# Dividing the attention's probabilities by their sums: from VectorE to ScalarE

**Profiler page.** The page is one execution under the profiler, slowest core; times in us unless marked ns, Lnnn a source line. Parts: engine busy times, 40 slices in busy tenths (PEclk is TensorE's granted clock), DMA queues, the critical chain, the costliest instruction groups (busy, mean ns, idle before and its releaser), DMA issues. The chain is left out here.

```text
span 10541.9 us, 190652 instructions
## 1 busy us (share of the span) xinstructions
PE 8147.6 (77%) x50752; PEld 4899.8 (46%) x50752; DVE 7486.8 (71%) x17415; ACT 4096.0 (39%) x9503; POOL 4754.9 (45%) x6705
## 2 busy tenths in 40 slices
PE   8888888888888888885577777777777777766783
PEld 4444444444444444443355555555555555554331
DVE  7766777777666777773677777777777777775664
ACT  4444444544444445442233333232323333222445
POOL 2222222222222222222777777777777777772000
PEclk9999999999999999997788888888888888877886
DMA  0000000000000000003777777777777777773105
GB/s 17 14 14 14 14 14 14 1 14 14 14 14 13 14 14 2 14 8 107 237 242 238 243 239 234 240 241 242 241 239 239 239 242 243 233 221 113 72 0 195
DMA packets 373866, 1254.47 MB, mean 119 GB/s; under 512 B 69400, under 2 KB 70936, under 8 KB 358424
## 3 DMA queue, kind: packets, MB, share of 16 engines
q0 software_dynamic: 284672, 950.76, 30.6%
q1 hardware_dynamic: 85640, 265.63, 6.6%
q10 hardware_dynamic: 2448, 25.69, 0.7%
HBM read 1055.68 MB, written 186.12 MB: 118 GB/s over the span
## 5 line engine op out<-in xcount | busy, mean ns | idle before, releaser
L286 POOL DMA_INDIRECT sa_got<-scratch_table,sa_idx x3456 | 3491.1, 1010 | 1156.0 <-issue 976.5
L945 POOL COPY at_kvsel<-at_kv 128x128 f32 x3136 | 1161.0, 371 | 3579.0 <-issue 3242.8
L361 DVE SCALAR_TENSOR_TENSOR sa_got<-sa_got,sa_frac 128x256 f32<-128x256 f32 x3456 | 1467.8, 479 | 837.7 <-DMA sa_got<-scratch_table,sa_idx 746.7
L533 PE MATMUL sa_p_turn<-sa_ident,sa_smp 128*128 128x128 f32 x3536 | 727.3, 324 | 1054.9 <-DVE sa_smp L367 996.0
L689 ACT ACTIVATE sa_samp<-sa_p_turn 128x384 f32<-128x384 f32 (+1 forms) x1200 | 578.8, 486 | 1992.4 <-PE sa_p_turn L533 1990.2
L1260 DVE SCALAR_TENSOR_TENSOR at_oimg<-at_vpad,at_taps,at_oimg (+1 forms) x1584 | 1090.6, 689 | 114.1 <-DVE at_oimg L1248 67.5
L533 PEld LDWEIGHTS sa_p_turn<-sa_ident,sa_smp 128*128 128x128 f32 x3536 | 481.0, 166 | 1276.8 <-issue 1258.5
L367 DVE SCALAR_TENSOR_TENSOR sa_smp<-sa_got,sa_frac 128x128 f32<-128x128 f32 x3456 | 1012.6, 348 | 40.9
L541 PE MATMUL sa_p_conv<-sa_samp,sa_wdcn 128*128 128x256 f32 x3744 | 984.2, 415 | 9.4 <-ACT sa_img L697 9.4
L1404 ACT ACTIVATE at_probT<-at_bank 128x512 f32<-128x512 f32 x784 | 468.1, 597 | 1072.0 <-PE at_bank L1025 1072.0
L1047 PE MATMUL at_bank<-at_vpad,at_diag 128*128 (+1 forms) x2016 | 864.3, 543 | 0.0
(11 more groups left out here) (240 smaller groups left out, 13689.6 us busy)
## 6 DMA issues: line engine op xcount, KB each, us to landing
scratch_table<-sa_trow SPq DMA_DIRECT2D x416, 256.0 KB
sa_got<-scratch_table,sa_idx POOLq DMA_INDIRECT x3456
at_flat<-in_x SPq DMA_DIRECT2D x16, 1568.0 KB, 10.3
scratch_after<-at_oimg SPq DMA_DIRECT2D x16, 1568.0 KB, 7.1
sa_shared<-scratch_after SPq DMA_DIRECT2D x16, 1568.0 KB, 9.9
sa_xin<-scratch_after SPq DMA_DIRECT2D x64, 392.0 KB, 5.6
scratch_after<-sa_img ACTq DMA_DIRECT2D x16, 1568.0 KB, 7.6
qu_xin<-scratch_after SPq DMA_DIRECT2D x16, 1568.0 KB, 6.5
```

The source lines that it names most:

```text
L286: pool.indirect_dma_start(out=got[rows, slot, k, :], out_offset=None, in_=tables[j][:, :], in_offset=bass.IndirectOffsetOnAxis(ap=cells[ro ...
L361: last = dve.scalar_tensor_tensor(out=got[rows, slot, k, 0:2 * C], in0=got[rows, slot, k, 2 * C:4 * C], scalar=parts(tap)[:, 0:1], in1=got ...
L533: last = pe.transpose(p_turn[(j + t + g) % 2][:, k * TP:k * TP + m], smp[0:m, g, k, :], ident[0:m, 0:m])
L945: copy = pool.tensor_copy(kvsel[:, buf(odd, v), :, k, :], kv[:, bass.ds(src, 1), :, :].rearrange("c o t p -> c (o t) p"))
```

**Starting point.**

- median of 3 executions: 10536.73 us (10533.2 to 10546.32)
- the profiled execution's own time: 10543.52 us
- its span: 10541.9 us
- attention phase, roughly the first 18 of 40 slices: about 4740 us
- in the first 4740 us, busy: TensorE: 4109.69 us
- VectorE: 3407.32 us
- ScalarE: 2258.22 us
- GpSimd: 1164.52 us
- one turn from an exponential to the next, in the stretch below: 3.14 us

**Reference program.**

```python
att = jnp.einsum('bpqhd,bpkhd->bphqk', q_pix * SCALE, k_sel)
att = jax.nn.softmax(att, axis=-1)
o = jnp.einsum('bphqk,bpkhd->bpqhd', att, v_sel).reshape(B, P2, W2, C)
...
lepe = _dwconv(v_img, lepe_w, lepe_b).transpose(0, 2, 3, 1)
o = (o + lepe) @ wo_w + wo_b
```

**Change tried.** VectorE keeps the reciprocal of the sums. The two multiplications of the probabilities by it become two activations on ScalarE (a copy with a scale for each partition), called after the copy of turned values; the semaphore that announces divided probabilities is now raised by ScalarE. VectorE waits for that semaphore, two windows back, before it writes the reciprocals.

```diff
--- before.py
+++ after.py
@@ -1163,7 +1163,7 @@
 
         @block.vector
         def _(dve):
-            for n in ("posed tapped x1 dev rn y vpad ysum qkmc lcopy top topidx nb rec pn oc x2 dev2 rn2 z fin".split()):
+            for n in ("posed tapped x1 dev rn y vpad ysum qkmc lcopy top topidx nb rec oc x2 dev2 rn2 z fin".split()):
                 dve.sem_inc(S[n], START)
             dve.wait_ge(S["const"], 144)
             for k in range(9):
@@ -1229,13 +1229,10 @@
                 dve.tensor_reduce(nmax[:, i, :], p_scores[:, i, :, 0:TOPK * WPX], AX.X, ALU.max,
                                   negate=True).then_inc(S["nb"], 1)
 
-            def normalise(n, i):
+            def invert(n, i):
                 dve.wait_ge(S["exp"], at(n + 1))
+                dve.wait_ge(S["pn"], at(n - 1))
                 dve.reciprocal(inv[:, i, :], tot[:, i, :]).then_inc(S["rec"], 1)
-                dve.wait_ge(S["rec"], at(n + 1))
-                for g in range(2):
-                    last = dve.tensor_scalar(prob[:, i, g, :], prob[:, i, g, :], inv[:, i, g:g + 1], None, ALU.mult)
-                last.then_inc(S["pn"], 1)
 
             def sums(r):
                 return oimg[:, bass.ds(r * CPX, CPX)].rearrange("c (r w) -> c r w", w=W)
@@ -1323,7 +1320,7 @@
                         elif not first:
                             outputs(n - 2, r - 1, v - 2 + NWIN, DVE_TAPS * (NCK * b + r))
                         tap(b, r, done, v)
-                        normalise(n, buf(odd, v))
+                        invert(n, buf(odd, v))
                         for k in range(done + 1, end):
                             tap(b, r, k, v)
                     if last:
@@ -1346,7 +1343,7 @@
 
         @block.scalar
         def _(act):
-            for n in ("sq std log log2 kcopy vcopy qc qrow vtc exp ptc sq2 std2 gelu padfree".split()):
+            for n in ("sq std log log2 kcopy vcopy qc qrow vtc exp pn ptc sq2 std2 gelu padfree".split()):
                 act.sem_inc(S[n], START)
             act.wait_ge(S["zero"], 3)
             act.wait_ge(S["qb"], 1)
@@ -1392,6 +1389,13 @@
                     last = act.activation(prob[:, i, g, :], p_scores[:, i, g, 0:TOPK * WPX], ACT.Exp,
                                           bias=nmax[:, i, g:g + 1], accum_out=tot[:, i, g:g + 1])
                 last.then_inc(S["exp"], 1)
+
+            def normalise(n, i):
+                act.wait_ge(S["rec"], at(n + 1))
+                act.sem_inc(S["issue"], 1)
+                for g in range(2):
+                    last = act.activation(prob[:, i, g, :], prob[:, i, g, :], ACT.Copy, scale=inv[:, i, g:g + 1])
+                last.then_inc(S["pn"], 1)
 
             def turned_values(n, i):
                 act.wait_ge(S["vt"], at(n + 1))
@@ -1458,6 +1462,7 @@
                             copy_probs(n - 1, buf(odd, v + 1))
                         exponent(n, buf(odd, v))
                         turned_values(n, buf(odd, v))
+                        normalise(n, buf(odd, v))
                         if v == 3 and not last:
                             queries_of_row(b, r + 1, 1 - odd)
```

**After the run.** The kernel now needs 0.86% more time.

The changed kernel takes 10629.46 us (median of 3, 10620.3 to 10638.1) against 10536.73 us before: 1.0086 times as long, with a 95% interval of 1.0063 to 1.0109. The profiled execution's span is 10636.5 us, against 10541.9 us.

What follows compares the result with a forecast made beforehand. The prediction took a loop through three engines, 3.14 us a turn, to set the attention's pace over 784 windows. Adding 78 us and taking 50 us back gave about +25 us: 10560 us, range 10480 to 10645 us.

Steps and rivals of the forecast that it cites:

- The division stays on the path: Attention loop: the division, 0.65 us of a 3.14 us turn, only changes engine and is not taken off the path.
- 0.1 us more in each turn: Attention loop: two ScalarE passes, about 0.7 us, plus about 0.05 us handover lengthen each turn; +78 us over 784 windows.
- About 50 us come back from VectorE: Exponentials' wait for a late maximum, mostly in windows with three taps: of about 73 us, 50 us are regained.
- The sum: Whole kernel: longer turns less VectorE's gain make about +25 us; slower by over 0.2% had chance 0.48.
- The way to a faster kernel: ScalarE's passes overlap, turn stays 3.14 us, all 73 us return: near 10465 us; faster by over 0.2% had chance 0.27.

**Why the prediction came out as it did.**

**The main cause.** The kernel became 0.86% slower, 10629.46 us against 10536.73 us, because the division lies in a loop that ScalarE, VectorE and TensorE go round once for each window (exponentials, reciprocal, division, turning, copy of the turned probabilities, next exponentials), and on ScalarE it takes longer: 0.91 us instead of 0.65, behind a handover of 0.12 us instead of 0.03. A short turn of that loop rose from 3.14 us to 3.48 us; the long turns of the kernel before, up to 3.95 us, in which VectorE was late with the maximum of the scores, came down to 3.48 us, which made good only a part. With the same passes on ScalarE but nobody waiting for them or reading them the kernel took 10359.35 us.

**The division stays on the path: held.** It was said that the division only changes engine and stays inside the loop. The profile of the changed kernel shows TensorE idle 252.4 us ahead of the turning, waiting for ScalarE's division (before, 74.3 us for VectorE's), and the run in which TensorE did not wait for it had 5.8 us there.

**0.1 us more in each turn: failed, a term that was mis-sized.** Measured were 0.34 us. The two passes were priced by ScalarE's copy of the turned values, also 128x256, at 0.39 us each and about 0.7 us together. But that copy has no scale read from the partitions. A pass of the division took 0.50 us and two took 0.91 us; with a constant as the scale a pass took 0.41 us, two took 0.72 us, a turn 3.29 us, and the kernel 10532.8 us in its one execution, level with the kernel before, 10530.35 us beside it. Those 0.7 us would thus have been a good estimate for a division by a constant. The Trainium skill, page "ScalarE: Activation LUTs", section "What ACT_TABLE_LOAD costs", puts 93 ns on each operand that holds one value per partition, and lets passes back to back overlap by 93 ns; the traces agree, with 501 - 409 = 92 ns and 2 x 501 - 910 = 92 ns. The rest of the 0.34 us is the handover, 0.09 us against the 0.05 us foreseen, and what two passes with a constant still take over VectorE's two (0.72 against 0.65 us); the turning starts 0.02 us sooner behind the division than before.

**About 50 us come back from VectorE: failed the other way.** Some 100 us came back: with two multiplications of the same size put back on VectorE, their products unused, the changed kernel took 10732.73 us, 103 us more (and about 200 us more than the kernel before, run beside it). The step that failed was taking away up to 148.2 us, the maximum's own waits at the starts of images, from the 220.8 us for which the exponentials waited. ScalarE's waits at those starts are shorter, 16 of 111.1 us in all, before and after the change. So not 73 but 110 us belonged to 176 windows in the midst of the images. And of these nothing was kept, where 23 us had been set aside for TensorE's work and the reciprocal's place behind a tap: the change took all 176 waits away.

**The sum: the direction held, the size did not, and the range held by luck.** Slower by over 0.2% was given the largest chance, 0.48, and the kernel is 0.86% slower. Foreseen were +78 - 50, about +25 us; measured were about +200 - 100. Both terms were too small, the cost by more, and as they have opposite signs the misses offset each other in part. With the measured cost and the foreseen 50 us back, the time would have been about 10690 us, outside the range of 10480 to 10645 us that was given.

The 200 us are less than 784 x 0.34 = 267 us, because not every turn was a turn of 3.14 us before. In the windows with three taps of the convolution on VectorE, 3.8 to 3.95 us long, VectorE and not the loop set the pace, and there the longer loop adds little (3.98 to 4.03 us with the two multiplications put back on VectorE); others took 3.30 to 3.37 us and rose to 3.48 to 3.56 us.

**The way to a faster kernel: did not come about.** It asked for passes on ScalarE that overlap so well that a turn stays at 3.14 us. With a constant as the scale it already came to 3.29 us; with the scale of the change the two overlap by only 0.09 us.

**What to carry to other kernels.**

Where no engine alone sets the pace, look for the loop that leads from a step of one window to the same step of the next through several engines, and price a move by what the moved work takes inside that loop, with its handovers; a mean busy share says nothing of it. VectorE, busy for 3407 of the first 4740 us, looked like the engine to relieve, and its relief was worth 100 us; the longer turn cost twice that. With one of the two passes left on VectorE and the other on ScalarE, side by side, a short turn took 3.07 us and the kernel 10465.47 us, 0.65% less than the kernel before. Price an instruction by a row with the same operands, not only the same shape: by one execution with a constant in its place, a scale per partition made the difference between level and 0.86% slower.

**What the runs showed of the hardware that was not expected.**

A pass of ScalarE over 128x256 took 386 to 390 ns (copy out of PSUM, no scale from memory), 409 ns (SBUF to SBUF, constant scale) and 501 ns (SBUF to SBUF, a scale for each partition).

Once in an image, where the loop over the rows of windows jumps back, a turn is longer in every trace looked at, and most in the fastest kernel. In one image it took 4.28 us before, 4.03 us after, 4.51 us with two multiplications put back on VectorE, 4.85 us with a constant as the scale, 5.05 us with one pass of the division on each engine, and 7.30 us where ScalarE made the division but nobody read it. In the last, GpSimd and TensorE show it (timeline, idle time and its releaser in brackets):

```profile
1888.64 0.29 POOL L946 COPY at_kvsel<-at_kv 128x128 f32 x1 [3.13 <-issue]
...
1891.72 0.92 PE L1010 MATMUL at_scores<-at_kvsel,at_qrow 32*64 32x256 f32 x8 [2.71 <-POOL at_kvsel L946]
```

GpSimd sits idle for 3.13 us, and the scores then wait 2.71 us for its copies. Why it pauses there was not tried.
